# Attention sums of two head groups in one PSUM bank, expert sums by tile, and a power operation for the deviations

## What was changed

Two head groups now share a bank. Their heads are interleaved, the even one's values stand in columns 0 to 8 and the odd one's in columns 16 to 24 of the same 32, and the eight products of a pair add up in one PSUM bank. A bank is copied, turned and added to the residual once for two groups, at step 9 and at step 1 of the next element. The banks of the other turns are fixed to match. The router and the split of `h2` move on VectorE from step 12, behind the guard's remainder, to step 11, ahead of it. The sum over an expert bank's parts is made for one token tile at a time, at steps 5, 6, 7 and 12, in place of once at step 11. The seed by integer arithmetic and the three Newton steps for the inverse deviation become one power operation and one Newton step, always on GpSimd; before, the first and the last of these ran on VectorE.

```diff
-TURN, EXPERT = 5, 6
-SUM_BANKS = (4, TURN)
+EXPERT = 6
+SUM_BANKS = (4, 5)
+H2_TURN, XS_TURN = SUM_BANKS
 GUARD_AT = slice(2 * P, 3 * P)
...
+def heads_of(t):
+    first = 2 * HG * (t // 2) + t % 2
+    return slice(first, first + 2 * HG - 1, 2)
...
+    put(pool.memset(minus_half[:, :, :], -0.5))
+    pow_c = Chain(pow_chain, per=4)
+    def deviations(k, norms):
+        pow_c.start(pool, k)
+        y, u = nr[:, 2, norms, :], nr[:, 3, norms, :]
+        pow_c.link(pool.tensor_tensor(y, nr[:, 0, norms, :], minus_half[:, norms, :], ALU.pow))
+        pow_c.link(pool.tensor_tensor(u, y, y, ALU.mult))
+        pow_c.link(pool.tensor_tensor(u, u, nr[:, 1, norms, :], ALU.mult), alone=True)
+        pow_c.link(pool.tensor_scalar(u, u, 1.5, None, ALU.add))
+        pool.tensor_tensor(y, y, u, ALU.mult).then_inc(rstd_done, 1)
+        pow_c.end()
     def centre(dst, k, n, ready, centred_s):
...
-        src = xs[:, :, :].rearrange("p i (h d) -> p i h d", d=HD)[:, :, HG * t:HG * t + HG, :]
-        gate_ = rows(0, b).rearrange("p i (h d) -> p i h d", d=HD)[:, :, HG * t:HG * t + HG, :]
-        pool.tensor_tensor(vals[:, :, HG * t:HG * t + HG, 0:HD], src, gate_, ALU.mult).then_inc(vals_done, 1)
+        src = xs[:, :, :].rearrange("p i (h d) -> p i h d", d=HD)[:, :, heads_of(t), :]
+        gate_ = rows(0, b).rearrange("p i (h d) -> p i h d", d=HD)[:, :, heads_of(t), :]
+        at = (t % 2) * (VW // 2)
+        pool.tensor_tensor(vals[:, :, heads_of(t), at:at + HD], src, gate_, ALU.mult).then_inc(vals_done, 1)
     def add(n, q):
...
+    pool.wait_ge(seeded2, B)
+    deviations(B + 1, SECOND)
...
-        act.wait_ge(summed, g + 1)
-        after(act, sums_turned, g)
-        act.activation(o_sb[:, :], ps[:, SUM_BANKS[t % 2], :], ACT.Copy).then_inc(sums_out, 1)
+    def sums_copy(b, pair):
+        act.wait_ge(summed, b * NG + 2 * pair + 2)
+        after(act, sums_turned, b * 2 + pair)
+        act.activation(o_sb[:, :], ps[:, SUM_BANKS[pair], :], ACT.Copy).then_inc(sums_out, 1)
...
             t, hh = divmod(s, HG)
-            first = isinstance(b, int) and b * NG + t < 1
-            if hh == 1 and not first:
-                sums_copy(b * NG + t - 1, t - 1)
+            if s == 1 and not (isinstance(b, int) and b == 0):
+                sums_copy(b - 1, 1)
+            if s == 9:
+                sums_copy(b, 0)
             if s == 13 and head:
                 router_exp(b - 1)
...
         chain.link(dve.tensor_scalar(nr[:, 0, k, :], mv[:, k, :, 1], LN_EPS, None, ALU.add))
-        dve.tensor_scalar(nr[:, 1, k, :], nr[:, 0, k, :], -0.5, None, ALU.mult)
-        chain.link(dve.tensor_scalar(nr[:, 4, k, :].bitcast(I32), nr[:, 0, k, :].bitcast(I32), 1, None,
-                                     ALU.arith_shift_right))
-        dve.tensor_scalar(nr[:, 2, k, :].bitcast(I32), nr[:, 4, k, :].bitcast(I32), -1.0,
-                          float(0x5F3759DF), ALU.mult, ALU.add).then_inc(seeded_s, 1)
+        dve.tensor_scalar(nr[:, 1, k, :], nr[:, 0, k, :], -0.5, None, ALU.mult).then_inc(seeded_s, 1)
         chain.end()
...
-    def finish_group(b, t):
-        g, cols = b * NG + t, slice(HG * HD * t, HG * HD * (t + 1))
-        dve.wait_ge(sums_turned, g + 1)
-        src = ps[:, SUM_BANKS[t % 2], :].rearrange("p (i h v) -> p i h v", i=NT, v=VW)
+    def finish_pair(b, pair):
+        n, cols = b * 2 + pair, slice(2 * HG * HD * pair, 2 * HG * HD * (pair + 1))
+        dve.wait_ge(sums_turned, n + 1)
+        src = ps[:, SUM_BANKS[pair], :].rearrange("p (g k v) -> p g k v", k=2, v=VW // 2)
         dve.reciprocal(rden[:, :, :], src[:, :, :, HD]).then_inc(den_chain, 1)
-        dve.wait_ge(den_chain, g + 1)
+        dve.wait_ge(den_chain, n + 1)
         dve.tensor_tensor(att[:, :, :, :], src[:, :, :, 0:HD],
-                          rden[:, :, :].unsqueeze(3).to_broadcast([P, NT, HG, HD]),
+                          rden[:, :, :].unsqueeze(3).to_broadcast([P, NT * HG, 2, HD]),
                           ALU.mult).then_inc(att_done, 1)
-        dve.wait_ge(att_done, g + 1)
+        dve.wait_ge(att_done, n + 1)
         apart(dve, based, b + 1)
         dve.tensor_tensor(xt[:, b, :, cols], xt[:, b, :, cols],
-                          att[:, :, :, :].rearrange("p i h d -> p i (h d)"), ALU.add).then_inc(x2_done, 1)
+                          att[:, :, :, :].rearrange("p (i h) k d -> p i (h k d)", i=NT),
+                          ALU.add).then_inc(x2_done, 1)
     def second_moments(n):
-        apart(dve, x2_done, (n + 1) * NG)
...
         dve.tensor_tensor(dst, src, g, ALU.mult).then_inc(expert_used, 1)
-    def finish_sums(n):
-        dve.wait_ge(added, (n + 1) * NT * (CPT - 1))
-        fin_c.start(dve, n)
-        fin_c.link(dve.tensor_tensor(acc2[:, :, :, :], acc[:, :, 0:2, :], acc[:, :, 2:4, :], ALU.add))
-        for i in range(NT):
-            ins = dve.scalar_tensor_tensor(ffn_row[:, i, :], acc2[:, i, 0, :], eps_of[1][:, i:i + 1],
-                                           acc2[:, i, 1, :], ALU.add, ALU.add)
-        fin_c.link(ins)
+    SUM_TILES = {5: 0, 6: 1, 7: 2, 12: 3}
+    def finish_sums(n, i):
+        dve.wait_ge(added, n * NT * (CPT - 1) + (i + 1) * (CPT - 1))
+        if i == 0:
+            fin_c.start(dve, n)
+        fin_c.link(dve.tensor_tensor(acc2[:, i], acc[:, i, 0:2, :], acc[:, i, 2:4, :], ALU.add))
+        fin_c.link(dve.scalar_tensor_tensor(ffn_row[:, i, :], acc2[:, i, 0, :], eps_of[1][:, i:i + 1],
+                                            acc2[:, i, 1, :], ALU.add, ALU.add))
     def finish(n):
...
-    dve.tensor_copy(siluT[:, :], ps[:, TURN, 0:B]).then_inc(dve_set, 1)
-    dve.wait_ge(seeded, 1)
-    newton(dve, Chain(nwt_chain), 0, FIRST, rstd_done)
+    dve.tensor_copy(siluT[:, :], ps[:, XS_TURN, 0:B]).then_inc(dve_set, 1)
     dve.wait_ge(rstd_done, 1)
...
-            first = isinstance(b, int) and b * NG + t < 1
             if isinstance(b, int) and b == 0 and s == 5:
                 dve.wait_ge(act_set, 8)
                 dve.wait_ge(rows_done, 6)
-            if hh == 2 and not first:
-                finish_group(b if t else b - 1, (t - 1) % NG)
...
-            if s == 11 and tail:
-                finish_sums(b - 2)
+            if s == 11 and head:
+                router(b - 1)
+                split_h2(b - 1)
             if s == 12 and prep:
                 guard_rest(b + 1)
-            if s == 12 and head:
-                router(b - 1)
-                split_h2(b - 1)
             if s == 13 and prep:
                 guard_third(b + 1)
...
             if head:
                 for q in (head_chunks if prep else last_head_chunks)[s]:
                     experts(b - 1, q)
+            if tail and s in SUM_TILES:
+                finish_sums(b - 2, SUM_TILES[s])
...
-    finish_group(B - 1, NG - 1)
+    finish_pair(B - 1, 1)
     second_moments(B - 1)
-    dve.wait_ge(seeded2, B)
-    newton(dve, Chain(nwt2_chain), 0, SECOND, rstd_done)
...
-    def sums(g, t, i):
+    def sums(b, t, i):
+        g, bank, heads = b * NG + t, SUM_BANKS[t // 2], heads_of(t)
         if i == 0:
             pe.wait_ge(vals_done, g + 1)
-            after(pe, att_done, g - 1)
+            if t % 2 == 0:
+                after(pe, att_done, b * 2 + t // 2 - 1)
         pe.wait_ge(expd, g * UNITS + 2 * i + 2)
         for hh in range(HG):
-            ins = mm(ps[VW * hh:VW * hh + VW, SUM_BANKS[t % 2], :], vals[:, i, HG * t + hh, :],
-                     probs[:, t % 2, hh, i, :], start=(i == 0), stop=(i == NT - 1), skip_group_check=True)
+            ins = mm(ps[VW * hh:VW * hh + VW, bank, :], vals[:, i, heads.start + 2 * hh, :],
+                     probs[:, t % 2, hh, i, :], start=(i == 0 and t % 2 == 0),
+                     stop=(i == NT - 1 and t % 2 == 1), skip_group_check=True)
         if i == NT - 1:
             ins.then_inc(summed, 1)
-    def sums_turn(g, t):
-        pe.wait_ge(sums_out, g + 1)
-        turn4(SUM_BANKS[t % 2], lambda i: o_sb[:, i * P:(i + 1) * P], sums_turned)
...
+    def sums_turn(b, pair):
+        pe.wait_ge(sums_out, b * 2 + pair + 1)
+        turn4(SUM_BANKS[pair], lambda i: o_sb[:, i * P:(i + 1) * P], sums_turned)
     def h2_turn(n):
...
+            if s == 1:
+                after(pe, guard_read, b + 1)
+                after(pe, logits_read, b - 1)
+            if s == 9 and prep:
+                pe.wait_ge(hT_done, b + 2)
             if hh:
-                if hh == 1 and t == 2 and prep:
-                    pe.wait_ge(hT_done, b + 2)
-                if hh == 1 and t == 3 and prep:
-                    pe.wait_ge(guard_read, b + 2)
-                if hh == 1 and t == 3 and head:
-                    pe.wait_ge(logits_read, b)
-                sums(g, t, hh - 1)
-            elif not (isinstance(b, int) and g < 1):
-                sums(g - 1, (t - 1) % NG, NT - 1)
+                sums(b, t, hh - 1)
+            elif t:
+                sums(b, t - 1, NT - 1)
+            elif not (isinstance(b, int) and b == 0):
```

(132 more changed lines are left out.)

1 line of the change is left out of this document (added).

## The computation

```python
mod = (silu(c) @ wmod).reshape(B, 6, 1, D)       # sa, ca, ga, sb, cb, gb
h = layernorm(x) * (1 + ca) + sa
q = h.reshape(B, T, 16, 8)                       # queries, keys and values are the same
attn = softmax((q q^T) * 8**-0.5 * m)            # m: 1 for tokens of one residue mod 8, sigmoid(w) else
x = x + ga * (attn @ q)
h = layernorm(x) * (1 + cb) + sb
p = softmax(h @ router_w.T + router_b);  gate = top 6 of p, normalised
x = x + gb * (sum_e gate[:, e] * (h @ expert_w[e])) / sum(gate)
```

## The kernel as it stood

| what | value |
|---|---|
| time before, median of 3 (lowest to highest) | 456.47 us (454.75 to 457.14) |
| the profiled execution | 455.03 us, its span 453.3 us |
| mean granted TensorE clock | 0.938 |
| busy share: PE, ACT, DVE, POOL | 84%, 72%, 64%, 53% |
| chain of waits, share of the span: PE, DVE, ACT, issue, POOL | 51%, 22%, 11%, 7%, 3% |
| stretch 202 to 252 us (one element): PE, DVE, ACT, POOL busy | 45.65, 34.38, 39.08, 29.52 us |
| transposes of the sums, line 1217 (128 with their copy from `o_sb`) | 22.0 us, mean 297 ns |
| copies of the sums, line 723 (32) | 19.2 us, mean 601 ns |
| GpSimd's short Newton operations, lines 349 to 352 | means 201 to 233 ns |

### Its profile

One profiled execution on the slowest core, in us unless ns is written; L12 is line 12 of the kernel. 1 busy time (PEld: TensorE's weight loads), 2 busy tenths in 40 slices (PEclk: granted clock), 3 DMA queues, 4 the chain that ended last, 5 costly groups with the idle time before them and its releaser, 6 DMA issues.

```text
span 453.3 us, 12994 instructions
## 1 busy us (share of the span) xinstructions
PE 380.1 (84%) x4321; PEld 139.4 (31%) x4321; DVE 290.2 (64%) x832; ACT 325.7 (72%) x434; POOL 238.7 (53%) x306
## 2 busy tenths in 40 slices
PE   2349886979999799979999899979997999994680
PEld 2213331333333233333333233423333333432330
DVE  8701481546656875587648873786658654689897
ACT  1328996898779687887779677948787778854180
POOL 4645241350578246953597358715793457146751
PEclk9979997999999899999999999969999999997766
DMA  1559562264226332462326232623255232000010
GB/s 59 209 130 228 159 219 73 56 208 115 57 56 209 116 81 54 113 202 59 79 55 224 65 84 58 230 59 77 54 159 158 68 71 56 1 13 12 1 29 17
DMA packets 40431, 45.00 MB, mean 99 GB/s; under 512 B 6200, under 2 KB 27472, under 8 KB 40400
## 3 DMA queue, kind: packets, MB, share of 16 engines
q1 hardware_dynamic: 40384, 44.60, 34.8%
q10 hardware_dynamic: 16, 0.00, 0.0%
HBM read 23.22 MB, written 21.36 MB: 98 GB/s over the span
## 4 chain that ended last, share of the span: by engine, by line
PE 51%; DVE 22%; ACT 11%; issue 7%; POOL 3%; SPq 2%; DMA 2%; DVEq 1%; ACTq 0%; POOLq 0%
PE ps L1287 18%; PE ps L1310 15%; PE ps L1272 10%; ACT probs L731 7%; PE ps L1217 5%; DVE parts L855 3%; PE ps L1276 2%; DVE gated L964 2%; POOL g_parts L524 1%; POOL acc L545 1%; DMA qry<-guard_scr 1%; DVE h_parts L1092 1%; DVE g_parts L892 1%; ACT parts L687 1%; DVE ffn_row L972 1%
## 5 line engine op out<-in xcount | busy, mean ns | idle before, releaser
L731 ACT ACTIVATE probs<-ps 128x1024 f32<-128x1024 f32 x256 | 255.0, 1031 | 65.9 <-PE ps L1276 60.7
L545 POOL TENSOR_TENSOR acc<-acc,gated 128x512 f32<-128x512 f32 x75 | 99.6, 1329 | 111.7 <-DVE gated L964 110.6
L1287 PE MATMUL ps<-probs,vals 128*32 128x512 f32 x1024 | 141.2, 624 | 0.0
L1272 PE MATMUL ps<-qry,keys 64*64 64x256 bf16 (+2 forms) x1536 | 91.5, 290 | 18.9 <-DMA qry<-guard_scr 9.4
L1310 PE MATMUL ps<-we_parts,h_parts 128*128 128x512 f16 x336 | 93.8, 393 | 15.8 <-DVE h_parts L1092 15.1
L1272 PEld LDWEIGHTS ps<-qry,keys 64*64 64x64 bf16 x1536 | 34.1, 106 | 130.7 <-issue 96.8
L964 DVE TENSOR_TENSOR gated<-ps,gate_n 128x512 f32<-128x512 f32 x75 | 51.4, 688 | 31.6 <-PE ps L1310 30.0
L1276 PE MATMUL ps<-qry,keys 64*64 64x128 bf16 x1024 | 59.3, 220 | 0.0
L1310 PEld LDWEIGHTS ps<-we_parts,h_parts 128*128 128x128 f16 x336 | 25.0, 99 | 58.6 <-issue 26.2
L1276 PEld LDWEIGHTS ps<-qry,keys 64*64 64x64 bf16 x1024 | 30.9, 109 | 0.0
L900 DVE RECIPROCAL rden<-ps 128x16 f32<-128x16 f32 x32 | 8.0, 251 | 34.0 <-PE ps L1217 33.9
(11 more groups left out here) (171 smaller groups left out, 431.9 us busy)
## 6 DMA issues: line engine op xcount, KB each, us to landing
qry<-qry_scr SPq DMA_DIRECT2D x64, 192.0 KB
qry_scr<-parts SPq DMA_DIRECT2D x8, 768.0 KB, 3.8
keys<-keys_scr SPq DMA_DIRECT2D x64, 96.0 KB
qry_scr<-parts SPq DMA_DIRECT2D x8, 512.0 KB, 2.9
keys_scr<-parts SPq DMA_DIRECT2D x8, 384.0 KB, 2.5
xt<-in_L_attn_x_dram SPq DMA_DIRECT2D x16, 128.0 KB, 3.8
keys_scr<-parts SPq DMA_DIRECT2D x8, 256.0 KB, 2.4
qry_scr<-parts SPq DMA_DIRECT2D x8, 256.0 KB, 2.6
```

The source lines that it names most:

```text
L545: pool.tensor_tensor(acc[:, i], acc[:, i], gated[:, (i * (CPT - 1) + cc - 1) % 2], ALU.add).then_inc(added, 1)
L731: act.activation(probs[:, t % 2, 2 * j:2 * j + 2, i, :], ps[:, 2 * j:2 * j + 2, :], ACT.Exp, scale=SCALE).then_inc(expd, 1)
L1272: mm(ps[r * RB:(r + 1) * RB, 2 * j + half, cols], keys[rows_, sl, j, at:at + RB], qry[rows_, sl, j, WEIGHED, cols], start=True, stop=True, ...
L1287: ins = mm(ps[VW * hh:VW * hh + VW, SUM_BANKS[t % 2], :], vals[:, i, HG * t + hh, :], probs[:, t % 2, hh, i, :], start=(i == 0), stop=(i = ...
```

## Timing with the edit

New time over old: 0.9544, so faster.

The changed kernel takes 435.43 us (median of four runs, 434.31 to 437.33), the kernel before beside it 456.81 us: a ratio of 0.9544 with a 95% interval from 0.9509 to 0.9579. It is faster by 21.4 us.

The account below looks back on a forecast made before the run. The prediction took the loop to be bound by TensorE and the few places where it waits. Turns 9.3 us, split 9 us, last norm 3 us and start 1 us made 22 us; less some 4 us, 438 us, range 429 to 449.

Parts of the forecast that it names:

- the term for the turns: Sum-bank turns on TensorE in the loop: sixteen of 32 go, 0.58 us each on the chain, 9.3 us saved.
- the term for the split of `h2`: Wait ahead of the first expert product: earlier router and split save 1.5 us of each 2.5 us wait, 9 us in all.
- such new waits: Work taken off the path that moves into new waits: some 4 us taken off the summed gain.
- The last norm: Seed to normalised rows at the end: 6.6 us becomes perhaps 3.6 us on GpSimd, saving 3 us, plus 1 us at the start.
- The way to a slower kernel: Tile sums at steps 5, 6, 7: VectorE waits for GpSimd's adds, expert banks free later, 23 us; 470 us; slower 0.04.

## Afterwards

### Why the prediction was right

The prediction gave 438 us with a range from 429 to 449 us; the kernel took 435.43 us, against 456.81 us before. The sum came out, but not its parts: the term for the turns was nearly four times too large, the term for the split of `h2` was put down to the router's move and owes more to another part of the edit, and the power operation gained in a second place that was not counted. That errors of both signs left the time 2.6 us from the forecast is luck.

**The main cause.** Half of the gain comes from what stands ahead of the split of `h2` on VectorE. The first expert product of each element needs that split, and TensorE waited 15.1 us for it, 2.9 us in each of five elements and 0.65 us in one. Ahead of the split stood the sum over the expert bank, 2.4 us of the 4.6 us from the read of the guard to the end of the split. With the router back behind the guard's remainder and the sum over the expert bank made whole again, the changed kernel took 446.57 us, 11.1 us more, and that wait was back with 15.7 us; the new place and the sum by tile alone, put into the kernel before, gained 10.5 us. The other half, 10.8 us, is what pairs and power operation gain without them.

**The order of VectorE: size near, its cause only in part.** The prediction counted 9 us. It named the sum among the things ahead of the split, but put the gain down to the router's and the split's new place, and treated the sum by tile as a risk only; 11.1 us were measured. With only the router and split put back the time rose by 3.1 us, and with only the whole sum put back by 7.9 us, though the router and split then stood ahead of the guard's remainder. So the whole sum is most of what made the split late. Beside it GpSimd's copy of the guard took 1.04 us in place of 0.33 us, but VectorE waited for that copy only 0.8 us in the whole kernel before and 0.4 us with the whole sum back, so the slower copy is not a second cause.

**The clock: left out.** In the kernel before, one wait for the split ended at 298.8 us, and TensorE then ran at half its clock (1.2 GHz) for some 6 us. Four of the five long waits were followed by such a stretch, 17 us in all. Over two elements the granted clock was 0.96 there and 1.00 in the changed kernel, and also 1.00 with order and sums alone. The attention products went from 624 to 608 ns on the mean, which is 4 us of TensorE's busy time over the whole kernel; with the whole sum and the old place of router and split put back they took 627 ns again. So a part of the 11.1 us is clock and not waiting. The Trainium skill, "TensorE: Matmul & The Clock Gate", Part 1, describes a gate with two levels that follows how busy TensorE has been; the fall behind a wait in this trace agrees.

**The turns: mis-sized.** The step was that sixteen turns, each four transposes of a sum bank in 0.58 us, lie on the path and give 9.3 us directly. Giving every head group its own bank again in the changed kernel cost 2.5 us, with overlapping intervals, and 0.2 us in the period by the two traces, although TensorE did 1.16 us more work in each element. Without the power operation the pairing is worth more: added to the kernel that has the new order and the sum by tile but the old Newton steps, it took the time from 445.65 to 440.06 us, 5.6 us. With the whole change TensorE no longer sets the pace by itself: its share of the chain of waits is 27% against 51%, and most of the work that is taken from it becomes waiting.

**Where the pace is set now.** The chain of the changed kernel runs at the end of each element from the guard's read over its remainder, its store and its load to the first score product; TensorE waited for that load in six elements where it had not waited before, 5.8 us in all. In the middle it runs over GpSimd's deviations, norms and adds, and over the tile sums that wait for those adds. The prediction took 4 us off for such new waits and did not say where they would stand.

**The last norm: near in the drain, and the loop left out.** The step was 3 us at the end and 1 us at the start, with 1 us allowed for the power operation; that took 1.04 us there. With the integer seed and the Newton steps put back the time rose by 4.6 us. At the end, the way from the variance to the normalised rows fell from 7.2 to 2.7 us, and 1.9 us of that were lost again, since the normalised rows took 2.98 us in place of 1.13 us while GpSimd added beside them: 2.6 us net. At the start only 0.3 us came (11.33 to 11.04 us). What was missed is the loop, where GpSimd's work on the deviations fell from 3.65 to 2.93 us. In two kernels without the pairing that differ by the power operation alone, the period of an element fell by 0.96 us, 4.8 us over five elements, and the drain by 2.8 us.

**The way to a slower kernel.** The prediction feared that the sum by tile would make VectorE wait for GpSimd's adds, 23 us in all, and hold back the expert banks. A part of it happened: the partial sums waited 8.1 us for GpSimd, a third of the 23 us. They and the row sums kept VectorE busy for 36.3 us in place of 14.2 us. TensorE's expert products waited 5.5 us for VectorE's reads of their banks, 0.8 us before, and their weight loads 19.0 us, 12.1 us before.

**What stays open.** The pairing undone (2.5 us), order and sum undone (11.1 us) and the power operation undone (4.6 us) add up to 18.2 us of 21.4 us. The missing 3.2 us lie between the pairing and the power operation: undone together they cost 10.2 us (445.65 against 435.43 us), 3.1 us more than the 2.5 and 4.6 us of the two alone. The order and the sum add to the rest plainly: 10.5 us without the pairing and the power operation, 11.1 us with them. By which wait the pairing and the power operation cover for one another was not traced. How much of the 11.1 us is wait and how much clock was not measured by itself.

### What to carry to other kernels

When a wait in the trace is to be removed, look for what occupies the engine just ahead of the awaited instruction, and put a time to each piece: here a row of sums, and not the order of two small steps, was most of it. A term that is "work on the bound engine" holds only as long as that engine stays the bound; after the other fixes a reduction of 1.16 us an element, counted as 9.3 us, was worth 2.5 us. A wait on TensorE can cost a second time, by the clock that falls behind it, as it did behind four of the five long waits here.

### What the runs showed of the hardware

- GpSimd's power operation took 1.67 us for 128x8 values and 1.04 us for 128x4, where a multiplication of either size took 0.20 us. It still replaced eight short steps at a gain: the whole work on 128x8 deviations fell from 3.65 to 2.93 us.
- VectorE and GpSimd instructions stretched when they ran beside each other: GpSimd's 128x128 copy from 0.33 to 1.04 us on the mean beside VectorE's sum, VectorE's Newton multiplication of 128x4 values from 0.16 to 1.20 us beside GpSimd's adds, and the row sum of 128x128 from 348 to 914 ns on the mean when it moved to steps where GpSimd is at work. The Trainium skill, "SBUF — State Buffer", Who interferes with whom, says that a VectorE instruction with two SBUF inputs and a GpSimd instruction that reads SBUF contend for a shared port; the copy beside the two-input sum agrees with it.
